# Score operands of an attention layer in two row halves of 64, with two and three PSUM banks for the two score passes

## The diff under test

The stack of a head has 64 rows: 48 of parts, two of classes, three of maxima. Heads 0 to 3 of a half stand in partitions 0 to 63, heads 4 to 7 in 64 to 127. The first pass takes heads 4 to 7 first, the second pass heads 0 to 3 first. `ps_a` has two banks and `ps_b` three. Each stack comes in two transfers, class rows in four instead of two; the register queries `qx` come from memory in two transfers in place of a copy by GpSimd. Maxima are ordered by head, then by tile, and go in two transfers of one half each. The register scores take two heads per matmul over 128 rows; their maximum is taken in two chunks.

```diff
+    G = 64
+    QD = HH // 2
-    MROW = 96
+    MROW = CLS + 2
...
+    NA, NB = 2, 3
...
-        if k == CROSS:
-            return [("window", i) for i in range(HH)]
...
+        for r in (1, 0):
+            h = QD * r
+            if k == SELF:
+                c += [("tile0", h), ("tile1", h), ("tile1", h + 2)]
+            if k == CROSS:
+                c += [("window", h + j) for j in range(QD)]
+            if k == CLASS:
+                c += [("full", h + j) for j in range(QD)] + [("reg", h)]
...
-        stk = sb("stk", [P, 2, NH, 2, S], BF16)
+        stk = sb("stk", [P, 2, 2, QD, 2, S], BF16)
...
-        ps_a = ctx.enter_context(nc.psum_tensor("ps_a", [P, 3, 512], F32))
-        ps_b = ctx.enter_context(nc.psum_tensor("ps_b", [P, 2, 512], F32))
+        ps_a = ctx.enter_context(nc.psum_tensor("ps_a", [P, NA, 512], F32))
+        ps_b = ctx.enter_context(nc.psum_tensor("ps_b", [P, NB, 512], F32))
...
-                sp.dma_start(stk[0:CLS, buf, h0:h0 + HH],
-                             part_scr[u].rearrange("t (d h) s q -> (t d) h s q", d=HD)[:, h0:h0 + HH]
-                             ).then_inc(stack_sem(g), 16)
+                for r in range(2):
+                    sp.dma_start(stk[G * r:G * r + CLS, buf, g % 2],
+                                 part_scr[u].rearrange("t (d h) s q -> (t d) h s q", d=HD)[:, h0 + QD * r:h0 + QD * (r + 1)]
+                                 ).then_inc(stack_sem(g), 16)
+                    if kind(u) == CLASS:
+                        sp.dma_start(qx[G * r:G * r + CLS, buf, g % 2, :, r, 0:REG],
+                                     part_scr[u].rearrange("t (d h) s q -> (t d) h s q", d=HD)[
+                                         :, h0 + QD * r:h0 + QD * (r + 1), 0, 0:REG]).then_inc(stack_sem(g), 16)
...
-                    c = c.unsqueeze(1).broadcast_to([2, HH, S])
-                    sp.dma_start(stk[CLS:CLS + 2, buf, h0:h0 + HH, s, :], c).then_inc(stack_sem(g), 16)
+                    c = c.unsqueeze(1).broadcast_to([2, QD, S])
+                    for r in range(2):
+                        sp.dma_start(stk[G * r + CLS:G * r + CLS + 2, buf, g % 2, :, s, :], c).then_inc(stack_sem(g), 16)
...
-                if i >= 2:
-                    pe.wait_ge(exp_done, i - 1)
+                if i >= NB:
+                    pe.wait_ge(exp_done, i - NB + 1)
...
-                    last = pe.matmul(ps_b[:, i % 2, at:at + b - a], stk[0:KB, buf, h, 1, t * P:(t + 1) * P],
-                                     stk[0:KB, buf, h, 0, a:b], start=True, stop=True)
+                    last = pe.matmul(ps_b[:, i % NB, at:at + b - a], stk[rows, buf, g % 2, j, 1, t * P:(t + 1) * P],
+                                     stk[rows, buf, g % 2, j, 0, a:b], start=True, stop=True)
...
-                if no >= 3:
-                    pe.wait_ge(max_taken, no - 2)
+                if no >= NA:
+                    pe.wait_ge(max_taken, no - NA + 1)
...
-                    return pe.matmul(dst, stk[0:KA, buf, h, 0, t * P:(t + 1) * P], stk[0:KA, buf, h, 1, a:b],
+                    return pe.matmul(dst, stk[rows, buf, g % 2, h % QD, 0, t * P:(t + 1) * P],
+                                     stk[rows, buf, g % 2, h % QD, 1, a:b],
...
-                        pool.tensor_copy(qx[0:CLS, buf, h0:h0 + HH, 0:REG],
-                                         stk[0:CLS, buf, h0:h0 + HH, 0, 0:REG]).then_inc(qx_ready, 1)
```

More of the change, by code:

```diff
@@ L44, in layer_kernel @@
     NM = NT * HH + 2
+    NSMALL = 10
+    NA, NB = 2, 3
     RING = 12
@@ L191, in max_chunks @@
         k = kind(g // 2)
-        if k == SELF:
-            return ([("tile0", 4 * i) for i in range(HH // 4)] + [("tile1", 2 * i) for i in range(HH // 2)])
-        if k == CROSS:
-            return [("window", i) for i in range(HH)]
-        if k == CLASS:
-            return [("full", i) for i in range(HH)] + [("reg", 0)]
-        return []
+        c = []
+        for r in (1, 0):
[6 more added lines that the diff above has]
+                c += [("full", h + j) for j in range(QD)] + [("reg", h)]
+        return c
     chunk_base = {}
@@ L252, in layer_kernel @@
         neg_half = sb("neg_half", [P, NT * NH])
-        stk = sb("stk", [P, 2, NH, 2, S], BF16)
-        qx = sb("qx", [P, 2, NH, 32], BF16)
-        qx_cls = sb("qx_cls", [1, 2, 2, NH, 32], BF16)
+        stk = sb("stk", [P, 2, 2, QD, 2, S], BF16)
+        qx = sb("qx", [P, 2, 2, QD, 2, 32], BF16)
+        qx_cls = sb("qx_cls", [1, 2, 2 * NH // 2, 32], BF16)
         pr = sb("pr", [P, RING, 2 * S])
@@ L275, in layer_kernel @@
         mt = sb("mt", [3 * NM, 2, P], BF16)
-        px = sb("px", [P, HH, NT, XC])
+        px = sb("px", [P, QD, NT, 2, XC])
         otx = sb("otx", [P, 2, XC])
@@ L325, in layer_kernel @@
         stack_ready = [sem(f"stack_ready{i}") for i in range(4)]
-        qx_ready = sem("qx_ready")
         max_scores, max_taken, max_parts = map(sem, ["max_scores", "max_taken", "max_parts"])
@@ L384, in stack_count @@
                 if live(gg // 2):
-                    total += 16 * (1 + (2 if kind(gg // 2) == CLASS else 0))
+                    total += 16 * (2 + (6 if kind(gg // 2) == CLASS else 0))
             return total
@@ L391, in max_count @@
                 if live(gg // 2):
-                    total += 16 * (NT + 1 if kind(gg // 2) == CLASS else NT)
+                    total += 16 * (4 if kind(gg // 2) == CLASS else 2)
             return total
@@ L437, in stacks @@
                     sp.wait_ge(filled, turn("reg_scores", g - 4) + 1)
-                sp.dma_start(stk[0:CLS, buf, h0:h0 + HH],
-                             part_scr[u].rearrange("t (d h) s q -> (t d) h s q", d=HD)[:, h0:h0 + HH]
-                             ).then_inc(stack_sem(g), 16)
+                for r in range(2):
[6 more added lines that the diff above has]
+                                         :, h0 + QD * r:h0 + QD * (r + 1), 0, 0:REG]).then_inc(stack_sem(g), 16)
             def class_rows(g):
-                u, h0, buf = g // 2, HH * (g % 2), (g // 2) % 2
+                u, buf = g // 2, (g // 2) % 2
                 sp.wait_ge(cls_stored, 16)
@@ L457, in max_rows @@
                 m = max_scr[g, 0:3 * n].rearrange("(k m) q -> k m q", k=3)
[L458 to L463, removed]
+                for r in range(2):
+                    at = G * r + MROW
+                    sp.dma_start(stk[at:at + 3, buf, g % 2, :, 0, :],
+                                 m[:, NT * QD * r:NT * QD * (r + 1)].rearrange("k (j t) q -> k j (t q)", t=NT)
+                                 ).then_inc(max_ready[g % 2], 16)
+                    if kind(u) == CLASS:
+                        sp.dma_start(qx[at:at + 3, buf, g % 2, :, r, :],
+                                     m[:, NT * HH + r].rearrange("k (j c) -> k j c", j=QD)
+                                     ).then_inc(max_ready[g % 2], 16)
             def store_parts(u):
@@ L500, in _ @@
                     for k in range(2):
-                        sp.dma_start(qx[CLS + k:CLS + k + 1], qx_cls[0:1, k]).then_inc(small_in, 16)
+                        for r in range(2):
+                            at = G * r + CLS + k
+                            sp.dma_start(qx[at:at + 1].rearrange("p b a j s c -> p (b a j) s c")[:, :, r, :],
+                                         qx_cls[0:1, k]).then_inc(small_in, 16)
                 if live((g + 1) // 2):
@@ L537, in second_pass @@
             def second_pass(g, c):
-                u, buf, h = g // 2, (g // 2) % 2, HH * (g % 2) + c
+                u, buf, r, j = g // 2, (g // 2) % 2, c // QD, c % QD
                 i = HH * half_no[g] + c
+                rows = slice(G * r, G * r + KB)
                 if c == 0:
                     pe.wait_ge(max_ready[g % 2], max_count(g))
-                if i >= 2:
-                    pe.wait_ge(exp_done, i - 1)
+                if i >= NB:
+                    pe.wait_ge(exp_done, i - NB + 1)
                 at = 0
                 for t, a, b in SPANS[kind(u)]:
-                    last = pe.matmul(ps_b[:, i % 2, at:at + b - a], stk[0:KB, buf, h, 1, t * P:(t + 1) * P],
-                                     stk[0:KB, buf, h, 0, a:b], start=True, stop=True)
+                    last = pe.matmul(ps_b[:, i % NB, at:at + b - a], stk[rows, buf, g % 2, j, 1, t * P:(t + 1) * P],
+                                     stk[rows, buf, g % 2, j, 0, a:b], start=True, stop=True)
                     at += b - a
@@ L554, in first_pass @@
                 what, h1 = chunk
-                u, buf, h0 = g // 2, (g // 2) % 2, HH * (g % 2)
+                u, buf, r = g // 2, (g // 2) % 2, h1 // QD
+                rows = slice(G * r, G * r + KA)
                 no = chunk_base[g] + i
@@ L558, in first_pass @@
                     pe.wait_ge(stack_sem(g), stack_count(g))
-                if what == "reg":
-                    pe.wait_ge(qx_ready, class_no(g) + 1)
-                if no >= 3:
-                    pe.wait_ge(max_taken, no - 2)
```

(70 more changed lines are left out.)

## The computation

```python
# self:
scores = jnp.einsum('bhqd,bhkd->bhqk', q, k) / jnp.sqrt(jnp.float32(HEAD_DIM))
scores = jnp.where(causal, scores, -jnp.inf)
# cross:
local_mask = jnp.abs(i - j) <= WINDOW // 2
# class:
key_mask = jnp.concatenate([jnp.ones((Bx, REG), bool), tok_mask], axis=1)
l = jnp.where(key_mask[:, None, None, :], logits, -jnp.inf)
a = jax.nn.softmax(l, axis=-1)
...
x = x + _L0_attn_ref(_layernorm(x, axis=-1), ...)
x = x + _L0_xattn_ref(_layernorm(x, axis=-1), ctx_1024, ctx_1024, ...)
x = x + _L0_ffn_ref(_layernorm(x, axis=-1), ...)
```

## The kernel as it stood

| | |
|---|---|
| measured, median of 3 | 529.95 us |
| span of the profiled execution | 529.1 us |
| TensorE matmul busy | 433.9 us (82%) |
| TensorE weight load busy | 296.0 us (56%) |
| VectorE busy | 377.0 us (71%) |
| ScalarE busy | 290.0 us (55%) |
| GpSimd busy | 172.4 us (33%) |
| chain that ended last | PE 42%, DMA 19%, issue 12%, DVE 11%, POOL 8%, ACT 5%, SPq 3% |
| maxima, L896 | 368 reductions, 222.2 us |
| exponentials, L838 | 384, 196.2 us |

### One profiled run, no edit

One profiled execution on the slowest core, in us unless ns is written; L12 is line 12 of the kernel. 1 busy time (PEld: TensorE's weight loads), 2 busy tenths in 40 slices (PEclk: granted clock), 3 DMA queues, 4 the chain that ended last, 5 costly groups with the idle time before them and its releaser, 6 DMA issues.

```text
span 529.1 us, 13604 instructions
## 1 busy us (share of the span) xinstructions
PE 433.9 (82%) x4921; PEld 296.0 (56%) x4921; DVE 377.0 (71%) x971; ACT 290.0 (55%) x659; POOL 172.4 (33%) x331
## 2 busy tenths in 40 slices
PE   5367989998998888888888886525499998999996
PEld 3145656665665656666656664311266665766653
DVE  3366788777786798898898884376367776877842
ACT  2104756766665647656665565320166665766773
POOL 8702364223332454564555456210101010010100
PEclk9988999999999999999999999755669999999998
DMA  3584335442453334553455421502113231323100
GB/s 104 157 170 115 68 91 123 105 115 61 96 124 93 67 91 99 127 140 98 105 135 128 93 62 35 120 0 64 34 39 65 48 76 37 78 45 77 38 24 13
DMA packets 56278, 44.41 MB, mean 84 GB/s; under 512 B 10018, under 2 KB 53396, under 8 KB 53908
## 3 DMA queue, kind: packets, MB, share of 16 engines
q1 hardware_dynamic: 56212, 43.54, 35.7%
HBM read 22.96 MB, written 20.55 MB: 82 GB/s over the span
## 4 chain that ended last, share of the span: by engine, by line
PE 42%; DMA 19%; issue 12%; DVE 11%; POOL 8%; ACT 5%; SPq 3%; ACTq 0%; POOLq 0%; DVEq 0%
PE ps_v L612 9%; DMA stk<-part_scr 8%; PE ps_b L547 8%; PE ps_a L566 7%; POOL pr L1099 6%; DMA stk<-cls_scr 5%; DMA max_scr<-mt 4%; DVE nm L896 3%; PE bench L667 2%; PE bench L700 2%; ACT pr L838 2%; PE bench L668 2%; PE bench L639 1%; SPq L459 1%; PE ps_a L580 1%
## 5 line engine op out<-in xcount | busy, mean ns | idle before, releaser
L896 DVE TENSOR_REDUCE nm<-ps_a 128x2 f32<-128x512 f32 (+2 forms) x368 | 222.2, 637 | 59.5 <-PE ps_a L566 58.4
L838 ACT ACTIVATE pr<-ps_b 128x384 f32<-128x384 f32 (+1 forms) x384 | 196.2, 528 | 79.3 <-PE ps_b L547 75.9
L566 PE MATMUL ps_a<-stk 96*128 96x256 bf16 (+2 forms) x768 | 135.0, 267 | 8.1 <-DMA stk<-cls_scr 8.0
L547 PE MATMUL ps_b<-stk 99*128 99x256 bf16 (+2 forms) x768 | 134.8, 259 | 4.8 <-ACT pr L838 4.4
L612 PE MATMUL ps_v<-pr,vv 128*32 128x256 f32 (+2 forms) x1536 | 89.5, 351 | 8.6 <-POOL pr L1099 7.9
L566 PEld LDWEIGHTS ps_a<-stk 96*128 96x128 bf16 x768 | 73.7, 102 | 34.3 <-DMA stk<-cls_scr 12.1
L1099 POOL TENSOR_SCALAR_AFFINE_SELECT pr<-pr 128x256 f32<-128x256 f32 (+1 forms) x128 | 65.0, 538 | 50.0 <-ACT pr L838 49.9
L547 PEld LDWEIGHTS ps_b<-stk 99*128 99x128 bf16 x768 | 64.1, 99 | 26.5 <-ACT pr L838 11.7
L612 PEld LDWEIGHTS ps_v<-pr,vv 128*32 128x32 f32 x1536 | 41.5, 110 | 37.7 <-POOL pr L1099 11.5
L1093 POOL TENSOR_SCALAR_AFFINE_SELECT pr<-pr 128x1024 f32<-128x1024 f32 x32 | 35.1, 1098 | 83.8 <-ACT pr L838 83.8
L777 ACT ACTIVATE mt<-bench 48x128 bf16<-48x128 bf16 (+1 forms) x48 | 12.9, 269 | 65.0 <-PE bench L639 64.9
(11 more groups left out here) (141 smaller groups left out, 537.6 us busy)
## 6 DMA issues: line engine op xcount, KB each, us to landing
stk<-part_scr SPq DMA_DIRECT2D x48, 384.0 KB
part_scr<-parts SPq DMA_DIRECT2D x48, 192.0 KB, 3.1
part_scr<-parts SPq DMA_DIRECT2D x48, 128.0 KB, 2.4
part_scr<-parts SPq DMA_DIRECT2D x48, 64.0 KB, 2.0
stk<-max_scr SPq DMA_DIRECT2D x96, 6.0 KB
out_dram<-xr SPq DMA_DIRECT2D x8, 128.0 KB, 3.7
xr<-in_x_dram SPq DMA_DIRECT2D x1, 896.0 KB, 5.7
max_scr<-mt SPq DMA_DIRECT2D x32, 12.0 KB
```

The lines of the kernel that those rows point to most:

```text
L547: last = pe.matmul(ps_b[:, i % 2, at:at + b - a], stk[0:KB, buf, h, 1, t * P:(t + 1) * P], stk[0:KB, buf, h, 0, a:b], start=True, stop=True)
L566: return pe.matmul(dst, stk[0:KA, buf, h, 0, t * P:(t + 1) * P], stk[0:KA, buf, h, 1, a:b], start=start, stop=True, skip_group_check=True)
L838: act.activation(pr[:, i % RING, 0:wd], ps_b[:, i % 2, 0:wd], ACT.Exp, scale=SCALE).then_inc(exp_done, 1)
L896: dve.tensor_reduce(dst, src, AX.X, ALU.max, negate=True).then_inc(max_taken, 1)
```

## Measured

The edit cost 11.1% of the run time.

The kernel after takes 588.17 us (median of four runs, 586.64 to 593.69) against 530.33 us before: a ratio of 1.1114 (95% interval 1.1047 to 1.1181). Medians and ranges in this document take in every run of a kernel, ratios only those within 1.5% of its fastest.

What follows compares the result with a forecast made beforehand. No one engine was taken to bound all three stages, TensorE coming closest. 529.95 us plus 10 (self), 5 (cross) and 6 (class) gave about 551 us, range 505 to 592; slower had 0.62, same 0.10.

Steps and rivals of the forecast that it cites:

- The sum: Whole kernel: 529.95 us plus 10 (self stage), 5 (cross stage) and 6 (class stage), about 551 us.
- Changes between 64 and 128 rows: Self and cross stages: 0.11 us each, two per masked step, partly covered by waits and overlap; 10 and 5 us put on.
- The class stage's loop through memory: Class stage: five more SyncE issues a half, 1.35 us, up to 19 us over 14 halves; counted as 6 us.
- Banks: Two first-pass banks let TensorE run less far ahead of VectorE; third second-pass bank gives little back; no size given.
- The rival, overlap: All stages: row change free, passes overlap, saving some 0.1 us a masked step, more in class stage; 510 us; faster 0.28.

## Afterwards

### Why the prediction was right on the side and wrong by size

The forecast was slower, 551 us, by 21 us; the kernel took 588.17 us, 58 us more than before. **The main cause is that the score matmuls contract 50 or 53 rows in 64-row halves of TensorE**: with rows 0 to 113 and 0 to 116 contracted at once, and banks, transfers and order of the change kept, the kernel took 537.23 us, and the old kernel with nothing but its rows cut to 50 and 53 took 581 us or more. (The kernel with both halves at once adds up the scores of two heads and so does not compute the layer, but runs as many matmuls of as many columns.) By spans, 54.5 of the 62.8 us between the two profiled runs go away with the 64-row form (591.9 to 537.4 us). Of the 62.8 us, 19.0 lie in the first four halves of the self stage, 19.6 from there to the end of the cross stage and 25.0 in the class stage; the two ends of the run give 0.8 back. The sum had 15 us for self and cross stage together and 6 for the class stage. What the 64-row form costs comes in two kinds.

*Changes between 64 and 128 rows.* The prediction took 0.11 us for each, two per masked step, and put 10 us on the self and 5 us on the cross stage. The price was right, the sum too low. The trace after shows 0.27 us from second pass to mask and from mask to first pass where it was 0.17 us: 0.10 us a change. The Trainium skill, "TensorEngine Tiling (Array Packing)", section "Tiling Modes", says that changing the tiling mode drains TensorE; the 0.10 us agree. One small 64-row matmul in each step of the old kernel's self and cross stages, 512 changes, made it 16.2 us slower (546.15 us), a third of 512 times 0.10: the prediction had said that other waits would cover part of the changes. From the fifth half to the end of the cross stage the 64-row form costs 23.5 us in all (271.8 us against 248.3 us with both halves of the rows at once), where the sum had 15 for the whole of both stages. Bench tasks over 128 rows stand between the passes as well; their share of the 23.5 us was not measured apart.

*TensorE's clock.* **This is the step that failed: the sum put the clock at nothing.** The prediction said nothing of it and read its rows in stretches at a granted clock of 1.00, the higher level, 2.4 GHz. But a group of 16 value products took 1.51 us up to 88 us of the run and 0.86 us later, while in the old kernel it was short from its first, at 49.7 us; the first four halves, from the first store of maxima to the fifth, took 51.53 us in place of 32.54. Only 2.3 us of these 19.0 are there with the small matmuls of 64 rows in the old kernel, whose clock rose at 46 us, so about 17 us are the clock (an estimate). It fell again in the class stage (granted 0.69 from 470 to 514 us, 1.00 in the old kernel late in that stage), where the 64-row form costs 10.4 us more than the same kernel with both halves of rows at once. Most of this goes with the clock: six class halves in which every group of value products was short took 9.0 to 9.8 us, about the 9.70 us of that kernel, and the longest with long ones 13.6. Why the clock is low is only narrowed down: one pair of changes in each step is not enough, since 256 of them left it up. In all four profiled kernels with score matmuls of 50 and 53 rows it rose late; whether the row count or something else in that form does it was not tried. Within one kernel it still differed: of four runs of the old kernel with fewer rows two took 581 us at a mean granted clock of 0.92, the others 622 and 632 us at 0.875 and 0.867.

*The class stage's loop through memory.* The prediction said five more issues a half, 1.35 us, and counted 6 us in all; the traces show six more, 13 for 7. From the end of the cross stage to the last half, the kernel with both halves of rows at once took 201.8 us where the old one took 187.2 us: 14.6 us. SyncE's issues from the store of the maxima to the last class rows ended after 5.9 us, before after 3.2 us: 2.7 us more, as some of the added issues took up to 0.77 us and not 0.27. Part of it comes back by a shorter landing, 2.02 us after these issues, where a half of the old kernel had 4.18. The direction was right, the size under half. These 14.6 us hold transfers, order, banks and the new way of the register scores together; which share each has was not tried.

*Banks.* The prediction said that two first-pass banks let TensorE run less far ahead of VectorE, and gave that no price. In the self and cross stages no price shows: with three and two put back, halves took 9.01 and 10.98 us against 8.95 and 11.00 us. The whole kernel took 582.85 us so, 5 us less, at a clock that rose earlier and was higher in the class stage; an effect of the banks there was not told apart from the clock's.

*The rival, overlap.* The prediction's way to the other side, 510 us, was that the change of rows costs nothing and the two passes stream together. The overlap happens: in the class stage, and in the cross stage between the first pass of one step and the second pass of the next, matmuls of opposite halves start 0.01 us apart. But the change of rows is not free, as shown above. The overlap is worth having once the form is there: with both passes in the same half the kernel took 652.63 us, mostly since its class stage was long at the lower clock (granted 0.54 from 500 to 600 us; 13.46 us a half for 10.14). Why the clock stays lower without the overlap is open.

### What to carry to other kernels

Before operands are packed into row halves, count the 128-row matmuls that stand between the packed ones: here each change cost 0.10 us of TensorE, and in the self and cross stages a mask matmul in each chunk of the first pass and the bench tasks between ate what the overlap gave. Price TensorE at both levels of its clock, and ask where the kernel climbs to the higher one; the kernel with fewer rows per matmul came to it about 40 us later here. To tell the two apart, add the change alone and take the row count alone, as two runs.

### What the runs showed that was not expected

- Score matmuls of 50 and 53 rows went with a TensorE clock that rose late (at about 59 to 105 us in four kernels, 43 to 47 us in the three kernels whose score matmuls use 96 rows or more). Idle time does not explain it: without the overlap TensorE was busy in 56.00 of 56 us from 44 to 100 us, and a group of value products still took 1.51 us at the end of it. In the class stage it fell again while TensorE was 99% busy (43.37 of 44 us at a mean of 0.69; without the overlap 99.74 of 100 us at 0.54).
- The granted clock prints 1.00 up to 88 us of the kernel after, while the same value products take 1.51 us and later 0.86. There the durations tell the level.
- Matmuls of opposite halves start out of the program's order: the program has two of the first pass, then two of the next second pass; the records show L584, L566, L584, L566 at 231.01, 231.02, 231.10 and 231.11 us. The Trainium skill, "TensorE: Matmul & The Clock Gate", section "The mechanism", has matmuls in program order in start and end. The starts in these records differ from it, and they decide here; the ends of matmuls in a profile are modelled, so of the ends no run here shows anything.
